# Attention with experts behind it: the work on GpSimd, SyncE and VectorE reordered, routing ranked later, output weights split by ScalarE and VectorE

## What was changed

The scatters and the routing batches take other steps: there are six batches, and a batch up to the fourth is ranked and placed two steps after it is chosen. GpSimd and SyncE issue the work of a step in another order. The loads of `w_out` start at step 30 where they started at step 32; their remainders (`out_low`) are taken by VectorE, where GpSimd took them. Of the loads of `w_in_all`, GpSimd issues the first in step 32, and SyncE issues the other seven in the second block, between its loads of slots. In steps 32 to 35 VectorE follows lists of its own.

```diff
-BATCHES = ((0, 4), (4, 8), (8, 11), (11, 13), (13, 14), (14, 15), (15, 16))
-LAST_STEP = B + 4
+BATCHES = ((0, 4), (4, 8), (8, 11), (11, 13), (13, 15), (15, 16))
+LAST_STEP = B + 3
...
-RAW_AT = {1 + 7 * i // 4: i for i in range(2 * NE)}
-BATCH_AT = {2 * q1 + 3: b for b, (q0, q1) in enumerate(BATCHES)}
...
-OUT_AT = {32: (0, 1), 33: (2, 3), 34: (4, 5), 35: (6, 7)}
+RAW_AT = {2 * i: i for i in range(2 * NE)}
+CHOOSE_AT = {2 * q1 + 3: b for b, (q0, q1) in enumerate(BATCHES)}
+PLACE_AT = {2 * q1 + (5 if q1 < 14 else 3): b for b, (q0, q1) in enumerate(BATCHES)}
+SCATTER_AT = {**{n + 14: (n,) for n in range(14)}, 28: (14, 15), 29: (16, 17), 30: (18, 19), 31: (20, 21), 32: (22, 23),
+              33: (24, 25), 34: (26, 27, 28, 29), 35: (30, 31)}
...
+                if not odd:
+                    if 0 <= q < NP:
+                        store_h2(q)
+                    if p + 3 < NP:
+                        load_graph(p + 3)
+                    if s < B:
+                        write_scores(s)
+                    if s in RAW_AT:
+                        load_raw(RAW_AT[s])
+                    if 0 <= q < NP:
+                        store_x2(q)
+                    if s < B:
+                        read_band(s)
+                else:
+                    if s < B:
+                        write_scores(s)
+                        read_band(s)
+                    if s - 1 in RAW_AT:
+                        store_split(RAW_AT[s - 1])
...
-            def out_low(e):
-                pool.wait_ge(out_hi, e + 1)
-                pool.tensor_tensor(w_out[:, e, :, D:2 * D], w_out[:, e, :, D:2 * D].bitcast(f32),
-                                   w_out[:, e, :, 0:D].bitcast(f32), ALU.subtract).then_inc(out_split, 1)
...
+                elif e == NE - 1:
                     pool.wait_ge(split_out, 16 * PARTS * NE)
...
+                if not odd:
+                    if 0 <= q < NP:
+                        rstd2_(q)
+                    if s < B:
+                        if s >= 1:
+                            subtract_max(s - 1)
+                        if s + 8 < B:
+                            gather(s + 8)
+                    for n in SCATTER_AT.get(s, ()):
+                        scatter(n)
+                    if s == B:
+                        subtract_max(s - 1)
+                        load_out(NE - 1)
+                        load_up(0)
+                    if a < NP:
+                        rstd0(a)
+                    if s == B - 2:
+                        for e in range(4):
+                            load_out(e)
+                else:
+                    if a < NP:
+                        rstd1_(a)
+                    if s - 1 < B:
+                        subtract_max(s - 1)
+                    if s - 1 in RAW_AT:
+                        low_raw(RAW_AT[s - 1])
+                    if a + 1 < NP:
+                        embed(a + 1)
+                    if a < NP:
+                        keep(a)
+                    if s + 8 < B:
+                        gather(s + 8)
+                    for n in SCATTER_AT.get(s, ()):
+                        scatter(n)
+                    if s == B - 1:
+                        for e in range(4, NE - 1):
+                            load_out(e)
...
+                    if s == B:
+                        out_high(2)
+                        exps(s - 1)
...
+                    if s == B + 1:
+                        out_high(3)
...
-                for e in OUT_AT.get(s, ()):
+                for e in {B - 1: (0, 1), B + 1: (4,), B + 2: (5,), B + 3: (6, 7)}.get(s, ()):
                     out_high(e)
...
+            def out_low(e):
+                dve.wait_ge(out_hi, e + 1)
+                dve.tensor_tensor(w_out[:, e, :, D:2 * D], w_out[:, e, :, D:2 * D].bitcast(f32),
+                                  w_out[:, e, :, 0:D].bitcast(f32), ALU.subtract).then_inc(out_split, 1)
...
+                if s == B:
+                    norm2(q)
+                    turned(t, 1)
+                    out_low(0)
+                    maximum(s - 1)
+                    take_logits(q)
+                    residual2(t)
+                    normalise(s - 1)
+                elif s == B + 1:
+                    turned(t, 1)
+                    choose(CHOOSE_AT[s])
+                    out_low(1)
+                    residual2(t)
+                elif s == B + 2:
+                    place(PLACE_AT[s - 1], True, True)
+                    norm2(q)
+                    out_low(2)
+                    out_low(3)
+                    take_logits(q)
+                elif s == B + 3:
+                    choose(CHOOSE_AT[s])
+                    place(PLACE_AT[s], True, True)
+                elif not odd:
...
                     if more:
                         qk(p + 1, 3)
-                    if s in BATCH_AT:
-                        choose(BATCH_AT[s])
+                    if s in PLACE_AT:
+                        place(PLACE_AT[s], True, False)
                     if turn:
                         turned(t, 1)
...
-                    if s in BATCH_AT:
-                        place(BATCH_AT[s])
                     if a < NP:
                         low(a)
                     if turn:
                         residual2(t)
+                    if s in PLACE_AT:
+                        place(PLACE_AT[s], False, True)
+                    if s in CHOOSE_AT:
+                        choose(CHOOSE_AT[s])
...
+            for e in range(4, NE):
+                out_low(e)
...
                     if more:
                         qk(p + 1, 3)
+                    if s in PLACE_AT and s < B:
+                        rank(PLACE_AT[s], q)
...
-                    if s in BATCH_AT:
-                        rank(BATCH_AT[s])
...
+                    if s in PLACE_AT and s > B:
+                        rank(PLACE_AT[s], q)
...
+            def load_up(e):
+                sp.dma_start(w_in[:, e, 0:3].bitcast(f32), w_up[e, 0:3].rearrange("c p f -> p c f")
+                             ).then_inc(weights_in[e], 16)
+                sp.dma_start(w_in[0:66, e, 3].bitcast(f32), w_up[e, 3, 0:66]).then_inc(weights_in[e], 16)
...
-            for t in range(4, 16):
+            for t in range(4, 12):
+                load_pair(t)
+            load_up(1)
+            load_up(2)
+            for t in range(12, 20):
                 load_pair(t)
             ready(1)
-            for t in range(16, TILES):
+            load_up(3)
+            load_up(4)
+            for t in range(20, 36):
                 load_pair(t)
-            for e in range(2, NE):
+            ready(2)
+            for e in range(5, NE):
+                load_up(e)
+            for t in range(36, TILES):
+                load_pair(t)
+            for e in range(3, NE):
                 ready(e)
```

More of the change, by code:

```diff
@@ L64 @@
 RING_BANKS = 3
-SEG_MADE, IDENT_MADE, PADS_MADE, EMPTY_MADE, ALL_MADE = 3, 6, 7, 9, 31
+SEG_MADE, IDENT_MADE, PADS_MADE, EMPTY_MADE, ALL_MADE = 3, 6, 7, 9, 30
 CHOICE_OPS, PLACE_OPS = 12, 8
-RAW_AT = {1 + 7 * i // 4: i for i in range(2 * NE)}
-BATCH_AT = {2 * q1 + 3: b for b, (q0, q1) in enumerate(BATCHES)}
[L70 to L73, removed]
-OUT_AT = {32: (0, 1), 33: (2, 3), 34: (4, 5), 35: (6, 7)}
+RAW_AT = {2 * i: i for i in range(2 * NE)}
[3 more added lines that the diff above has]
+              33: (24, 25), 34: (26, 27, 28, 29), 35: (30, 31)}
 def attention_block(nc, dram, shared):
@@ L434, in scatter @@
                                             entry[:, c, n, :], None).then_inc(scattered, 16)
-            def out_low(e):
-                pool.wait_ge(out_hi, e + 1)
-                pool.tensor_tensor(w_out[:, e, :, D:2 * D], w_out[:, e, :, D:2 * D].bitcast(f32),
-                                   w_out[:, e, :, 0:D].bitcast(f32), ALU.subtract).then_inc(out_split, 1)
             def load_up(e):
[L442 to L459, removed]
+                for half in range(2):
+                    product_done(pool, ("v", B - 1, half))
                 pool.dma_start(w_in_all[:, e, 0:3].bitcast(f32), w_up[e, 0:3].rearrange("c p f -> p c f")
@@ L467, in load_out @@
                         product_done(pool, ("qk", NP - 1, j))
+                    pool.wait_ge(x_lo, 2 * NP)
+                    pool.wait_ge(kept, NP)
+                    pool.wait_ge(score_mm, 2 * (B - 2))
                     for n in (B - 4, B - 3):
@@ L470, in load_out @@
                             product_done(pool, ("v", n, half))
-                    pool.wait_ge(score_mm, 2 * (B - 2))
-                    pool.wait_ge(x_lo, 2 * NP)
-                    pool.wait_ge(kept, NP)
+                elif e == NE - 1:
                     pool.wait_ge(split_out, 16 * PARTS * NE)
                 pool.dma_start(w_out[:, e, :, D:2 * D].bitcast(f32), dram["wout"][e].rearrange("(c p) n -> p c n", p=P)
-                             ).then_inc(out_raw[e], 16)
+                               ).then_inc(out_raw[e], 16)
```

(70 more changed lines are left out.)

## The program it belongs to

```python
emb = tok_emb[input_ids] + seg_emb[segment_ids] + pos_emb[None, :S, :]      # 32 sequences x 128 tokens x 192
h = layer_norm(emb + (graph @ emb) @ dense_w + dense_b) * ln_gamma + ln_beta
# banded attention, 12 heads of 64, offsets -32..32, zeros outside the band take part in the softmax
attn = softmax(pad(band(Q, K)), axis=-1)
h = h + (attn @ V) @ Wo + bo
# mixture of 8 experts, two for each token
xf = layer_norm(h)                                        # 4096 tokens
topk_vals, topk_idx = top_k(xf @ Wr.T, 2)
w = softmax(topk_vals)
y = gelu(xf @ Wi[e].T + bi[e]) @ Wo[e].T + bo[e]          # F = 768
out = h + sum over the two experts of w * y
```

## Where the time went without the edit

| what | value |
|---|---|
| time, median of 3 (lowest to highest) | 1062.77 us (1060.92 to 1064.65) |
| profiled execution: its time, its span | 1067.09 us, 1065.3 us |
| granted TensorE clock, mean | 0.929 |
| busy: PE / DVE / ACT / POOL | 847.9 / 561.4 / 446.5 / 507.6 us |
| PE busy in 460 to 560 us | 86.94 us |
| PE busy in 560 to 600 us | 27.81 us |
| PE busy in 600 to 660 us | 6.65 us |
| PE busy in 680 to 1065 us | 322.91 us |
| `w_in_all<-w_up`, first part of each load | 8 loads of 1152.0 KB, 13.9 us from issue to landing |
| `w_out<-in_wout` | 8 loads of 576.0 KB, 10.1 us |

### Its profile

The page is one execution under the profiler, slowest core; times in us unless marked ns, Lnnn a source line. Parts: engine busy times, 40 slices in busy tenths (PEclk is TensorE's granted clock), DMA queues, the critical chain, the costliest instruction groups (busy, mean ns, idle before and its releaser), DMA issues. The chain is left out here.

```text
span 1065.3 us, 19477 instructions
## 1 busy us (share of the span) xinstructions
PE 847.9 (80%) x6265; PEld 753.9 (71%) x6265; DVE 561.4 (53%) x1445; ACT 446.5 (42%) x874; POOL 507.6 (48%) x497
## 2 busy tenths in 40 slices
PE   1479999989889799989796510888888888888895
PEld 1468888978778698768685400777777777777784
DVE  2556766576556766475565362344444444434453
ACT  2235555545455455434453310344434444334442
POOL 4454434525446525634533993245444444444452
PEclk9988999999899999989898655799999999999998
DMA  7134555445536637546545974233222222222210
GB/s 170 38 101 128 142 151 150 135 115 142 128 94 145 148 88 153 141 98 100 115 94 81 307 210 119 53 45 47 42 43 44 44 44 44 44 39 41 41 17 1
DMA packets 160338, 103.42 MB, mean 97 GB/s; under 512 B 76754, under 2 KB 148628, under 8 KB 160242
## 3 DMA queue, kind: packets, MB, share of 16 engines
q1 hardware_dynamic: 138786, 66.11, 26.9%
q0 software_dynamic: 20544, 33.70, 14.8%
q10 hardware_dynamic: 912, 2.36, 0.8%
HBM read 52.45 MB, written 51.28 MB: 97 GB/s over the span
## 5 line engine op out<-in xcount | busy, mean ns | idle before, releaser
L1356 POOL DMA_INDIRECT out_rows<-ffn_yw,ffn_pair x71 | 112.0, 1577 | 187.4 <-PE ps_xT L1464 89.5
L1478 PE MATMUL ps_h<-w_in_all,ffn_xT 128*128 (+1 forms) x710 | 144.9, 351 | 0.5 <-issue 0.5
L1429 DVE TENSOR_TENSOR ffn_y_part<-ps_y,ffn_out_b 128x192 f32<-128x192 f32 x71 | 25.4, 358 | 199.5 <-PE ps_y L1501 199.5
L1478 PEld LDWEIGHTS ps_h<-w_in_all,ffn_xT 128*128 128x128 f32 (+1 forms) x710 | 115.6, 192 | 17.7 <-issue 0.9
L1393 ACT ACTIVATE ffn_hT_hi<-ps_hT 128x512 fp32r<-128x512 f32 (+1 forms) x142 | 62.0, 488 | 115.5 <-PE ps_hT L1490 115.5
L1463 PE MATMUL ps_xT<-ident,ffn_x 128*128 128x128 f32 x71 | 23.3, 328 | 93.8 <-DMA ffn_x<-x_rows,ffn_pair 93.6
L1128 PE MATMUL ps_o<-probT,v 128*64 128x128 f32 x768 | 69.6, 308 | 32.8 <-DVE probT L750 29.6
L1501 PE MATMUL ps_y<-w_out,ffn_hT_hi 128*128 x426 | 94.3, 357 | 0.7 <-ACT ffn_hT_hi L1393 0.7
L1348 POOL DMA_INDIRECT ffn_x<-x_rows,ffn_pair x71 | 74.3, 1047 | 40.6 <-issue 20.7
L1385 ACT ACTIVATE ffn_h<-ps_h 128x768 f32<-128x768 f32 x71 | 57.6, 812 | 80.8 <-PE ps_h L1478 80.8
L567 ACT ACTIVATE score<-ps_s 128x1024 f32<-128x1024 f32 x64 | 51.9, 811 | 82.9 <-PE ps_s L1103 82.9
(11 more groups left out here) (177 smaller groups left out, 1883.6 us busy)
## 6 DMA issues: line engine op xcount, KB each, us to landing
shear<-score SPq DMA_DIRECT2D x32, 768.0 KB, 5.0
prob<-shear SPq DMA_DIRECT2D x32, 390.0 KB, 3.9
w_in_all<-w_up POOLq DMA_DIRECT2D x8, 1152.0 KB, 13.9
w_out<-in_wout POOLq DMA_DIRECT2D x8, 576.0 KB, 10.1
up_raw<-in_wi SPq DMA_DIRECT2D x8, 384.0 KB
w_up<-up_hi SPq DMA_DIRECT2D x8, 384.0 KB
w_up<-up_raw SPq DMA_DIRECT2D x8, 384.0 KB
w_up<-up_hi SPq DMA_DIRECT2D x16, 192.0 KB
```

The costliest lines, as they stand in the source:

```text
L1356: pool.indirect_dma_start(out, bass.IndirectOffsetOnAxis(ap=token(t), axis=0), yw[t % 3][:], None, bounds_check=T - 1, oob_is_err=False, c ...
L1478: mm = pe.matmul(ps_h[t % 2][:, c0:c1], xT[k][0:n, cx, :], w_in[0:n, bass.ds(e, 1), cw, c0:c1].rearrange("p o f -> p (o f)"), start=i == 0 ...
```

## Measured

Run time went down by 4.8%.

The changed kernel takes 1011.21 us (median of 4, 1008.79 to 1014.75) against 1061.85 us before (median of 4): a ratio of 0.9524, 95% interval 0.9489 to 0.9559. The forecast was 1036 us, in a range of 1020 to 1048.

A forecast was written before the change was run, and what follows sets the result against it. The prediction took a chain of small steps and weight loads to bound the seam between the blocks: 29.5 us removed, less added costs, gave about 26 us net, so 1036 us, between 1020 and 1048.

The forecast's parts named there:

- the last statistics: At the seam: ready at 604.5 us, taken up by GpSimd only at 616.44 behind scatters and remainders; 12 us come back.
- the slot weights' 128x2 product: At the seam: L928 takes 10.70 us and ends with GpSimd's four remainders; 10.5 us come back.
- the loads: At the seam: with seven of eight moved behind it, about half of the 14 us wait until 658.54 returns, 7 us.
- added work: At the seam: one place and two remainders on VectorE stand in the same chain, costing some 2 us.
- choosing experts at a step's end: In the middle of attention: it frees VectorE for evictions, worth perhaps 3 us.
- `w_out` loaded in steps 30 and 31 beside the scores: Late in attention: output weights loaded beside score traffic should cost as much as choosing at a step's end gains, 3 us.
- the seven loads in the expert block: In the second block: loads of 1.38 MB run far ahead of their tiles and may slow gathers and adds by 2 us.
- The way to a slower end: Moved loads paid in full: 36 us of stalled gathers, 15 of delayed scores, about 1084 us; chance of slower 0.04.

## Review

### Why the forecast was too cautious

The forecast summed the seam between attention and the experts and set the middle of attention at nothing. It was right in direction, and in mechanism at the seam, and missed the larger part. The stretches below are cut in the profiled executions, whose spans differ by 52.6 us; "sequence 8" stands for the exponentials of sequence 8, and so on.

**The seam was right.** The forecast counted 12 us for the last statistics, which GpSimd now takes up at once, 10.5 for the slot weights' 128x2 product, held beside GpSimd, and 7 for the loads, less 2 for added work: 27.5 us. Last statistics to first expert product took 65.5 us before and 39.4 after, a gain of 26.1 us. The first two gave 11.8 and 10.5 us; the wait at the end fell from 14.62 to 5.07 us, but VectorE's last four remainders took 5.16 of that, so that the loads gave 4.4 us where 7 were counted, and the added work cost some 0.6 us where 2 were counted. The product took 10.70 us beside GpSimd's four subtractions and 0.16 us with those on VectorE. The Trainium skill, in SBUF — State Buffer, section "SBUF: two separate sides", calls the port pair of VectorE and GpSimd an exclusive lock held for a whole instruction. The trace agrees as far as the product ended with a GpSimd subtraction, but it ended with the last of four that took 10.31 us, not with the first; that the lock was the cause is not tested by a run.

**The middle of attention was the step that failed, and the main cause of the outcome.** The forecast gave 3 us for choosing experts at a step's end, took them back for the weight loads, and had no term at all for the new order of GpSimd's and SyncE's work within a step. Measured from sequence 8 to sequence 28, the steps became 48.2 us shorter, of 52.6 us in all. Two things did most of it, in nearly equal parts, and the runs separate them:

- *A split that waited ahead of the critical subtraction.* GpSimd took the remainder of a weight split in the step in whose last operation ScalarE made the high part. It waited 88.1 us for that between 200 and 540 us, and gather, scatters, the reciprocal root and the subtraction of the maxima stood behind. The Trainium skill, in TensorE: Matmul & The Clock Gate, section "Architectural detail: the array is 16× 32×32, not 1× 128×128", calls GpSimd's queue strictly first-in, first-out for each of its Q7 cores; the trace agrees: maxima that were ready at 273.08 us were taken up at 279.95, behind the queued work. With the remainder one step later, SyncE's order changed along and a split in every second step, sequences 8 to 28 became 21.3 us shorter. In the changed kernel, putting GpSimd's even steps back cost 21.7 us of total time, 15.0 of them between sequences 8 and 28.
- *Routing in mid-step.* With the experts chosen at the end of a step and placed two steps later, in six batches and with the scatters shifted to match, and nothing else of the change, the kernel took 1049.89 us against 1064.77 for the kernel before in the same runs, and sequences 8 to 28 became 21.1 us shorter. Before, choosing and placing stood in the middle of VectorE's step, ahead of evictions that TensorE waited for: its waits for an evicted `probT` between 200 and 540 us fell from 19.0 to 7.3 us. With both items they became 41.4 us shorter, and the kernel took 1033.31 us against 1065.71. The remaining 6.8 us are not taken apart.

The forecast named no wait in the middle of attention; the only row that it had for attention's steps was TensorE's busy time, 86.94 of 100 us in 460 to 560 us, an average that looks nearly full. But an undisturbed pair of steps takes 29.8 us in either kernel, and before, steps with a split, a batch or both took up to 23 us where their neighbours took 14 or 15. Ten undisturbed pairs are 298 us; the changed kernel took 298.5 for these twenty steps, the kernel before 346.7.

**The two parts of the first item need one another.** With the remainder alone moved, the kernel took 1088.84 us, 24 us more than before, because SyncE's stores of the split, which wait for it, stood ahead of the scores' write (95.2 us of such waits between 200 and 540 us, against 43.0). With the scores' write alone put ahead of the stores it took 1069.78, against 1064.77 before. With the remainder moved and the whole of SyncE's new order, which puts the read of the band ahead of the stores as well, it took 1054.56 against 1065.71, and such waits of SyncE fell to 1.4 us. That run also spaced the splits two steps apart, which may have given some 3 us (an estimate: one remainder fewer in the stretch, and steps with a remainder alone were 3 us longer in the kernel before than in the changed one); no run moves the spacing alone.

**The loads cost more than forecast.** The forecast gave 3 us for `w_out` loaded in steps 30 and 31 beside the scores. Sequences 28 to 31 took 14.7 us longer than before; with both orders changed but the loads at step 32, they took 45.6 us instead of 58.5. In the timeline of the changed kernel:

```profile
516.60 3.44 POOL L458 DMA_DIRECT2D w_out<-in_wout  x4
...
517.42 0.36 SPq L278 DMA_DIRECT2D prob<-shear  x1
...
522.69 0.52 SPq L269 DMA_DIRECT2D shear<-score  x1
...
534.09 0.96 DVE L819 TENSOR_REDUCE band_max<-prob 128x12 f32<-128x780 f32 x1 [15.63 <-DMA prob<-shear]
```

and its DMA issues from 510 to 560 us (KB each, us to landing):

```profile
w_out<-in_wout POOLq DMA_DIRECT2D x8, 576.0 KB, 11.2
...
shear<-score SPq DMA_DIRECT2D x1, 768.0 KB, 13.8
```

The read of the band that SyncE issued at 517.42, while GpSimd was issuing four loads, took 16.6 us to land, where the median of the whole execution is 3.8, and VectorE waited 15.63 us for it. The next write of the scores took 13.8 us to land, where the median is 4.4.

The forecast gave 2 us for the seven loads in the expert block, and that block became 10.3 us longer. The six kernels with all loads at the end of attention have expert blocks of 394.4 to 399.6 us; the two with seven loads inside have 405.7 and 409.7. By this comparison the loads cost at least 6 us, and 10.3 against the kernel before. TensorE's waits for gathered tiles in that block (before, then changed: total us, times, longest):

```profile
PE ps_xT L1463 <- DMA ffn_x<-x_rows,ffn_pair: 50.6, 57, 1.8
...
PE ps_xT L1507 <- DMA ffn_x<-x_rows,ffn_pair: 57.3, 61, 5.4
```

The timeline of the changed kernel shows the longest of these waits:

```profile
621.09 0.38 SPq L1354 DMA_DIRECT2D w_in_all<-w_up  x1
...
621.52 0.46 SPq L1356 DMA_DIRECT2D w_in_all<-w_up  x1
...
622.04 0.38 SPq L1354 DMA_DIRECT2D w_in_all<-w_up  x1
...
622.38 1.05 POOL L1392 DMA_INDIRECT ffn_x<-x_rows,ffn_pair  x1 [0.30 <-issue]
...
629.05 0.48 PE L1507 MATMUL ps_xT<-ident,ffn_x 128*128 128x128 f32 x1 [5.36 <-DMA ffn_x<-x_rows,ffn_pair]
```

Two weight loads go out, and TensorE waits 5.36 us for a tile gathered behind them. That the loads far ahead of their tiles would slow gathers was right; the size was not. This term is a comparison of stretches; no run changes the loads of the expert block alone.

**The way to a slower end** (all moved loads paid in full, 36 us in the expert block and 15 beside the scores) did happen in kind, but at 10.3 and 12.9 us (58.5 less 45.6). From sequence 28 to the end of the kernel, the change gained 7.6 us net against the kernel before: 26.1 at the seam and 6.5 from sequence 31 to the last statistics, less 14.7 and 10.3.

### What to carry to other kernels

Where a loop repeats, take the time of each turn before the share of busy time: turns that differ by half point at queued work, and the operations in the long ones name it. On an engine that works in order, an operation that waits for another engine's last act of the step belongs behind the work others wait for, or one step later; and the queue that consumes its result has to be moved with it, or the wait only changes place. Large prefetches beside a short DMA round trip on the critical path can treble its landing time (13.8 us instead of 4.4 here); they belong where no such trip is waited for.

### What was not expected of the hardware

A VectorE operation on 128x2 numbers was held across four GpSimd operations, not one (10.70 us instead of 0.16). TensorE's granted clock fell after its gaps: in 360 to 460 us before, it was 0.93 with TensorE busy 89.99 us, and after the change 1.00 with it busy throughout. So a stall cost more than its own length: behind the stall of step 14, in which TensorE stood idle for 2.29 us and soon after for 0.79, the granted clock was 0.50 (1.2 GHz) in 285 to 289 us, and a value product of five matmuls took 1.95 us there, against 1.14 us before the stall. A read of 390 KB, issued among four weight loads of 576 KB each, took 16.6 us to land instead of 3.8, and a write of 768 KB issued behind them 13.8 us instead of 4.4.
